# A two-layer graph network: the relation layer with 480 sorted tiles, eight gathered tiles a step, and source rows that come out of the matmul already turned

## The chip, the cores and the metric

The kernel runs on one core of one Trainium2 chip. The metric is the device time in microseconds (us) of one execution; lower is better. Engines are named as in the profile: PE is TensorE (PEld its weight loads), DVE is VectorE, ACT is ScalarE, POOL is GpSimd, and SP (SyncE) only issues DMAs.

## The reference

There are 6250 nodes with 128 features each and 200,000 edges, sorted by `dst`. The first layer is a two-stage weighted neighbour mean with dense layers and norms. The second layer, which the change touches, sums messages over typed edges (32 relations made from 8 bases):

```python
hsrc = h[src]
coef = w_comp[etype]
msg = jnp.zeros((hsrc.shape[0], weight.shape[2]), dtype=h.dtype)
for b in range(weight.shape[0]):
    msg = msg + hsrc @ weight[b] * coef[:, b][:, None]
msg = msg * norm
node_repr = jax.ops.segment_sum(msg, dst, num_segments=h.shape[0])
node_repr = node_repr + bias_param
return jax.nn.relu(node_repr)
...
x = _layernorm(x + _L0_gnn_ref(x, edge_index, edge_weight, L0_gnn_W1, L0_gnn_b1, L0_gnn_W2, L0_gnn_b2), axis=-1)
x = _layernorm(x + _L1_gnn_ref(x, src, dst, edge_type_32, edge_weight1, L1_gnn_weight, L1_gnn_w_comp, L1_gnn_bias_param), axis=-1)
```

## The kernel before

Up to about 2110 us the kernel builds a dense weighted adjacency in DRAM and multiplies it with the nodes in two layers of four passes. From then on it works on the relation layer. A tile is 128 edges. The kernel has two ways to get the rows `h[src]` of a tile onto the chip:

- **Gathered tiles** (the last 1568 - 428 = 1140). POOL issues one indirect DMA per tile (L803), which fetches 128 rows of 512 bytes from `x1_table` in DRAM. Ten tiles make a step, in two parts of four and six. The rows go into a ring of six parts, and a part may be fetched when the part four before it has been multiplied (`RECENT_UNITS = 4`).
- **Sorted tiles** (the first 428). While the dense passes run, their edges are scattered in DRAM (L781, one indirect DMA per tile) into 7 classes by source, 64 tiles per class. A group is four sorted tiles of one class, so there are 7 x 16 = 112 groups, one per step. The nodes of a class are 7 blocks of 128 rows that stay in SBUF as three bf16 parts (`XS` high and middle, `LOW`). DVE writes a one-hot matrix of 128 nodes by 512 edges for each of the 7 blocks (L1800). PE multiplies row parts (stationary) by one-hots (moving, 512 columns): 7 x 3 = 21 matmuls into PSUM bank 2 (L1304). What comes out is features by edges. ACT copies it to SBUF (L1013, `GT`), PE turns it with four transposes (L1339), and ACT copies it again (L1020, `G2`).

In either case the rows of a tile are then the stationary side of a matmul with a matrix of coefficient times place (`C`, 104 columns, L1330, for gathered tiles; `C2`, 336 columns, L1350, for sorted ones, called "wide"). DVE adds the results to two rings of sums (L1821, L1830). The coefficients come from four relation groups marked by ACT (L978 to L987), a few small matmuls on PE (L1287, L1291) and a copy by ACT (L996). Half of the wide matrices are then made by ACT (16 instructions, L1006), the other half by DVE (L1792).

Whenever 128 nodes are complete, 8 matmuls with the basis weights follow (L1369, "a block"; 51 of them, in 46 of the 114 steps). They share PSUM bank 7 with the coefficients and wait for the copy L996. Twelve result chunks and one rest are transposed, added to the residual and normalized on the way.

The order of each engine is written out by hand, step by step. PE in a step: part 0 of the gathered tiles, then source matmuls of the group two steps ahead in seven portions, and between them the transposes of the next group, wide 0 and 1, the coefficients of two steps ahead, blocks if any, wide 2 and 3, and part 1 of the gathered tiles. `UNITS` lists the users of a ring of six PSUM banks in that order. All of it is unrolled; nothing is decided at run time.

Of the kernel before, what the change touches and what calls it, by code (L numbers as in the profile page):

```python
# [5 lines left out]
P = 128  # L6
# [30 lines left out]
STEP_TILES = 10  # L37
# [3 lines left out]
RECENT_UNITS = 4  # L41
# [3 lines left out]
REGION = 428  # L45
CLASSES = 7
CLASS_BLOCKS = NBLK // CLASSES
CLASS_TILES = 64
PER = 4
# [139 lines left out]
def scatter_after(t):  # L189
    return FIRST_SCATTER + t * 2 // 3  # L190


def rows_until(half):
    return sum(PARTS_OF_STEP[n % 2][1] - PARTS_OF_STEP[n % 2][0] for n in range(half % HELD_UNITS, half + 1, HELD_UNITS))

# [5 lines left out]
def marked_to(step):  # L201
    return 2 * (step + 1) + groups_to(step)
# [34 lines left out]
def regular(nc, flag, x, src, dst, etype, w, w1, lin1, b1, lin2, b2, Wrel, wcomp, brel, out):  # L237
    with ExitStack() as ctx:
# [45 lines left out]
        arena = sb("arena", [P, 23680])  # L284
# [51 lines left out]
        GT = [unused[:, j * 512:(j + 1) * 512] for j in range(2)]  # L336
# [14 lines left out]
        MEMB = h1_flat[:, 4672:4672 + CLASSES * REGION // 2].bitcast(BF16).rearrange("p (k t) -> p k t", t=REGION)  # L351
# [4 lines left out]
        LATER_h = cut(20480, REGION // 2).bitcast(BF16)  # L356
        SPILL = cut(16832, REGION)
# [8 lines left out]
        TABLE2 = cut(16832, GROUPS * PER)[0:1, :].bitcast(I32)  # L366
        PARTS = range(TYPED)
        TOTALS = cut(23664, 14).bitcast(BF16)[:, 0:CLASSES * TYPED].rearrange("p (k h) -> p k h", h=TYPED)
# [94 lines left out]
        s_turned = sem("sources_turned_copied")  # L463
# [65 lines left out]
        def messages_of(c):  # L529
# [3 lines left out]
            return HR_MIXED if sum(OUT_CHUNKS[c]) > LAST_S + 1 else HR_SORTED  # L533

# [18 lines left out]
        def _(sp):  # L553
# [63 lines left out]
            def types_spread(s):  # L617
# [12 lines left out]
                for t in range(4):  # L630
# [3 lines left out]
                    sp.dma_start(to[:, 0:n, :], bass.AP(etype.tensor, tile * P, [[0, RELS], [4 * P, n], [1, P]])).then_inc(s_etb[s % 2], 16)  # L634
# [172 lines left out]
        def _(act):  # L807
# [165 lines left out]
            def relations(s):  # L973
                if s >= 2:
                    act.wait_ge(s_coef, s - 1)
                full, last = STEP_TILES // 4 * P, STEP_TILES % 4 * RELS
                act.wait_ge(s_etb[s % 2], 64 * (s // 2 + 1) + (16 if s == STEPS - 1 else 0))
                nc.scalar.activation(RELT[s % 2][:, 0:full], ETB[s % 2][:, 0:full], ACT.Square, bias=rel_of[:, 0:1]).then_inc(s_apart, 1)  # L978
                nc.scalar.activation(RELT[s % 2][0:last, full:full + P], ETB[s % 2][0:last, full:full + P], ACT.Square, bias=rel_of[0:last, 0:1]).then_inc(s_apart, 1)
# [5 lines left out]
                nc.scalar.activation(RELT[s % 2][0:last, full:full + P], RELT[s % 2][0:last, full:full + P], ACT.Relu, scale=-1.0, bias=ones[0:last, 0:1]).then_inc(s_rel, 1)  # L985
# [73 lines left out]
            turned_copied(0)  # L1059
# [3 lines left out]
            for s in range(OUT_AT[-1] + 3):  # L1063
                if KEPT_CHUNK + s < len(CHUNKS):
                    halved(KEPT_CHUNK + s)
                if s + 1 < GROUPS:
                    turned_copied(s + 1)
# [15 lines left out]
        def _(pe):  # L1083
# [114 lines left out]
            def members_ranked():  # L1198

                pe.wait_ge(s_memb, 1)  # L1200
                pe.wait_ge(s_xtc, TBLK)
                for j in range(CLASSES):
                    for h in PARTS:
                        n = min(P, REGION - h * P)
                        last = nc.tensor.matmul(bank(7, 1, 256 + h * CLASSES + j)[0:n, :], MEMB[:, j, h * P:h * P + n], ones_h[:, 0:1], start=True, stop=True)
                last.then_inc(s_tot, 1)

            def columns_ranked(r):
# [4 lines left out]
                for i, j in enumerate(range(3 * r, min(3 * r + 3, CLASSES))):  # L1213
                    nc.tensor.matmul(bank(4 + i, REGION), LATER_h[:, 0:P], MEMB[:, j, :], start=True, stop=False)
# [1903 lines left out]
```

## Time and profile before

| | us |
|---|---|
| median of 3 runs | 4145.14 (4141.42 to 4150.01) |
| profiled execution | 4141.53 |
| span of the profile | 4139.8 |
| from 0 to 2110 us: everything ahead of the relation layer's steps | 2110 |
| from 2110 to 4075 us: steps of the relation layer | 1965 |
| from there to the end | 65 |

In a row of the profile a group of instructions has its line, engine and operation, then what it writes and reads with the shape, and how often it was executed. A matmul of 32-bit numbers shows as two records. Behind a bracket stands the idle time of the engine before it, and what ended it: an instruction of another engine, "issue" if it was nothing that the profile shows, "remote" if a semaphore whose update can't be put down to an instruction.

### The profile page before, as it was taken

To read this page: it belongs to the slowest core of one execution; us is meant where nothing else is said; L and a number is where in the kernel's file an instruction comes from. 1 tells how busy PE (TensorE), PEld (TensorE's weight loads), DVE (VectorE), ACT (ScalarE), POOL (GpSimd) and SP (SyncE) were. 2 spreads that over 40 slices of the span, in tenths; PEclk is the share of its full clock that TensorE was granted. 3 is DMA by queue.
4 is the path that set the end of the run, shared out by engine and by line. 5 is a ranking of instruction groups with operands and counts; after the bars stand their busy time and mean duration, and the time that the engine had idled before them with its cause. 6 is when DMAs were issued, how large, how long until landed. Compare 5 with 4: busy or idle time off the path is not lost.

```text
span 4139.8 us, 53669 instructions
## 1 busy us (share of the span) xinstructions
PE 3430.5 (83%) x16942; PEld 2332.7 (56%) x17077; DVE 2289.6 (55%) x4227; ACT 1751.9 (42%) x5244; POOL 2377.0 (57%) x2636
## 2 busy tenths in 40 slices
PE   3999999989999999999867777777777777777775
PEld 3889898865443445444345555555555555555554
DVE  7999999967866730221244444444454544454443
ACT  5999999940000000000144444444444434444332
POOL 6888888830178755554065545545565555565544
PEclk7999999999999999999988888888898888998888
DMA  6677777788799999999722222212222222222222
GB/s 186 193 205 207 204 207 208 205 255 271 240 262 276 263 273 291 277 277 289 232 66 56 58 53 61 60 47 59 64 64 59 60 57 55 60 66 57 53 58 45
DMA packets 532798, 618.53 MB, mean 149 GB/s; under 512 B 74011, under 2 KB 460127, under 8 KB 532399
## 3 DMA queue, kind: packets, MB, share of 16 engines
q1 hardware_dynamic: 478895, 528.52, 44.5%
q0 software_dynamic: 53616, 86.51, 8.3%
q8 instruction: 140, 2.29, 0.2%
q14 instruction: 147, 1.20, 0.1%
HBM read 445.83 MB, written 168.99 MB: 149 GB/s over the span
## 4 chain that ended last, share of the span: by engine, by line
PE 52%; ACT 20%; issue 13%; DMA 6%; DVE 5%; another core or an unknown queue 3%; POOL 1%; DVEq 0%; SPq 0%; ACTq 0%; POOLq 0%
PE PS L1252 20%; PE PS L1304 11%; ACT arena L851 10%; PE PS L1350 6%; DMA arena<-adjacency 5%; ACT arena L867 5%; PE PS L1330 5%; PE PS L1369 4%; ACT arena L1006 2%; PE PS L1291 2%; PE PS L1140 1%; PE PS L1339 1%; DVE arena L1464 0%; PE PS L1184 0%
## 5 line engine op out<-in xcount | busy, mean ns | idle before, releaser
L803 POOL DMA_INDIRECT arena<-x_table,rec x1140 | 1114.3, 977 | 936.3 <-PE PS L1330 546.4
L781 POOL DMA_INDIRECT sorted_records<-arena x428 | 510.2, 1192 | 544.2 <-PE PS L1252 435.7
L1140 PE MATMUL PS<-arena 128*98 128x128 f32 x6272 | 762.4, 278 | 47.0 <-ACT arena L867 12.3
L1140 PEld LDWEIGHTS PS<-arena 128*98 128x98 f32 x6272 | 707.8, 166 | 98.1 <-issue 51.4
L738 POOL TENSOR_SCALAR arena<-iota,H,arena 128x98 f32<-128x98 f32 x980 | 678.3, 705 | 90.3 <-PE PS L1140 87.5
L1830 DVE TENSOR_TENSOR arena<-arena,PS 128x336 f32 x448 | 226.0, 505 | 900.1 <-remote 337.7
L1304 PE MATMUL PS<-H,X 128*128 128x512 bf16 x1437 | 484.1, 412 | 170.3 <-issue 144.4
L851 ACT ACTIVATE arena<-arena 128x98 f32<-128x98 f32 x1568 | 598.9, 723 | 11.6 <-DVE arena L1544 11.6
L1252 PE MATMUL PS<-arena,X 128*128 128x512 f32 (+1 forms) x1274 | 540.4, 577 | 34.1 <-DMA arena<-adjacency 33.7
L1252 PE MATMUL PS<-arena,H 128*128 128x512 f32 (+1 forms) x1274 | 529.0, 571 | 13.7 <-DMA arena<-adjacency 13.4
L867 ACT ACTIVATE arena<-PS 98x1024 f32<-98x1024 f32 x392 | 534.1, 1362 | 12.1 <-remote 6.3
L1546 DVE TENSOR_TENSOR arena<-PS,H 128x2048 f32<-128x2048 f32 x196 | 447.2, 2281 | 0.0
L1725 DVE TENSOR_TENSOR arena<-arena 128x1536 f32<-128x1536 f32 (+1 forms) x192 | 344.1, 1792 | 150.7 <-DMA arena<-adjacency 144.3
L1330 PE MATMUL PS<-arena 128*128 128x104 f32 x2280 | 332.9, 286 | 110.6 <-issue 109.7
L1252 PEld LDWEIGHTS PS<-arena,X 128*128 128x128 f32 x1274 | 238.1, 192 | 315.4 <-issue 200.1
L1006 ACT ACTIVATE arena<-XT 128x42 f32<-128x42 f32 x1792 | 407.8, 322 | 0.1
L1330 PEld LDWEIGHTS PS<-arena 128*128 128x128 f32 x2280 | 323.9, 205 | 145.9 <-issue 116.8
L1252 PEld LDWEIGHTS PS<-arena,H 128*128 128x128 f32 x1274 | 239.1, 190 | 292.0 <-issue 215.0
L1304 PE MATMUL PS<-H,arena 128*128 128x512 bf16 x780 | 323.5, 415 | 5.9 <-issue 5.7
L1350 PE MATMUL PS<-arena 128*128 128x336 f32 x896 | 323.1, 487 | 0.6 <-issue 0.6
L996 ACT ACTIVATE XT<-PS 128x112 f32<-128x112 f32 (+1 forms) x114 | 30.2, 265 | 675.0 <-remote 668.5
L1304 PEld LDWEIGHTS PS<-H,X 128*128 128x128 bf16 x1568 | 145.9, 104 | 299.0 <-issue 238.6
(261 smaller groups left out, 3456.4 us busy)
## 6 DMA issues: line engine op xcount, KB each, us to landing
arena<-adjacency SPq DMA_DIRECT2D x294, 768.0 KB
adjacency<-arena SPq DMA_DIRECT2D x196, 784.0 KB
arena<-adjacency SPq DMA_DIRECT2D x98, 832.0 KB
arena<-x_table,rec POOLq DMA_INDIRECT x1140
XT<-sorted_source_rows SPq DMA_DIRECT2D x112, 128.0 KB
arena<-in_edge_type SPq DMA_DIRECT2D x226, 48.0 KB
arena<-in_edge_type SPq DMA_DIRECT2D x226, 32.0 KB
XT<-sorted_relations SPq DMA_DIRECT2D x448, 8.0 KB
```

Source lines behind the costliest of these rows:

```text
L738: last = nc.gpsimd.tensor_scalar(S1[:, r, :], iota[:, 0:M1], K1T[:, v:v + 1], WWT[:, v:v + 1], ALU.is_equal, ALU.mult)
L781: pool.indirect_dma_start(rec2_d, bass.IndirectOffsetOnAxis(ap=SLOT[:, t:t + 1], axis=0), R4[:, t, :], None).then_inc(s_scat, 16)
L803: pool.indirect_dma_start(G[:, step % HELD_STEPS * STEP_TILES + j, :], None, x1_d, bass.IndirectOffsetOnAxis(ap=SRC[:, t:t + 1], axis=0)). ...
L851: nc.scalar.activation(S1[:, r, :], S1[:, r, :], ACT.Copy, scale=WWT[:, v:v + 1]).then_inc(s_wa, 1)
L867: nc.scalar.activation(ST[0:M1, n % 3, q * GROUP * P:(q + 1) * GROUP * P], PS[0:M1, q * GROUP * P:(q + 1) * GROUP * P], ACT.Copy).then_inc ...
L1006: made = nc.scalar.activation(C2[i % 2][:, c, b, :], PLACE2[:, c, :], ACT.Copy, scale=COEF[i % 2][:, at:at + 1])
L1140: last = nc.tensor.matmul(bank(2 * q + j // 4, P, j % 4 * P)[0:M1, :], S1[:, r, :], S2[:, r, :], start=True, stop=True)
L1252: last = nc.tensor.matmul(bank(bank0 + c, nb * P), (X, H1)[l][:, k, :], AB[n % 4][:, off:off + nb * P], start=(k == 0), stop=(k == NBLK - 1))
L1304: last = nc.tensor.matmul(bank(2), rows_part, ST2[i % 2][:, j, :], start=(j == 0 and a == 0), stop=(j == CLASS_BLOCKS - 1 and a == 2))
L1330: last = nc.tensor.matmul(bank(UNIT_BANKS[n % RING_BANKS], BASIS, (j - first) // PAIR * BASIS), G[:, s % HELD_STEPS * STEP_TILES + j, :], ...
L1350: nc.tensor.matmul(bank(UNIT_BANKS[n % RING_BANKS], WIDE_BASIS), G2[i % 2][:, c, :], C2[i % 2][:, c, :, :].rearrange("p b j -> p (b j)"), ...
L1546: nc.vector.tensor_tensor(S2[:, whole, :], bank(4, P).unsqueeze(1).to_broadcast([P, BATCH, P]), each(K2T, n).to_broadcast([P, BATCH, P]), ...
```

## The change

More tiles are sorted and fewer gathered: `REGION` goes from 428 to 480, `CLASS_TILES` from 64 to 72, so there are 7 x 18 = 126 groups. A step has eight gathered tiles (four and four) in place of ten. That makes (1568 - 480) / 8 = 136 steps in place of 114, and 1088 gathers in place of 1140. A part may now be fetched when the part five before it is done. There are still 51 blocks, now in 47 steps.

The source matmul is turned round: the one-hot of 128 nodes by 128 edges is stationary, and the 128 columns of a row part move. The result is edges by features, so the transposes (L1339), their copy (L1020) and their place in `UNITS` go; ACT's one copy writes `G2` directly. A group takes 4 x 7 x 3 = 84 matmuls of 128 columns in place of 21 of 512. They stand in four portions of 21 in the step in place of seven portions of 3. With eight tiles the relation marks of the two tiles left over (L979, L985, and a matmul on 64 partitions) go too.

The rest of the diff moves buffers for the larger sort, splits one DVE subtraction in two, and spreads 480 scatters over the same dense passes (3/5 pass-steps each in place of 2/3).

```diff
-STEP_TILES = 10
+STEP_TILES = 8
 PARTS_OF_STEP = [(0, 4), (4, STEP_TILES)]
...
-RECENT_UNITS = 4
+RECENT_UNITS = 5
...
-REGION = 428
+REGION = 480
...
-CLASS_TILES = 64
+CLASS_TILES = 72
...
 for step in range(STEPS):
-    if step == 0:
-        UNITS.append((0, "turn", 0))
     UNITS.append((step, "tile", 0))
-    if step + 1 < GROUPS:
-        UNITS.append((step + 1, "turn", 0))
...
-    return FIRST_SCATTER + t * 2 // 3
+    return FIRST_SCATTER + t * 3 // 5
...
             def sources_copied(i):
                 act.wait_ge(s_gs, i + 1)
                 if i >= 2:
-                    act.wait_ge(s_u, UNIT[i - 2, "turn", 0] + 1)
-                nc.scalar.activation(GT[i % 2], bank(2), ACT.Copy).then_inc(s_gc, 1)
-
-            def turned_copied(i):
-                n = UNIT[i, "turn", 0]
-                act.wait_ge(s_u, n + 1)
-                if i >= 2:
                     act.wait_ge(s_u, UNIT[i - 2, "wide", PER - 1] + 1)
-                nc.scalar.activation(G2[i % 2].rearrange("p t c -> p (t c)"), bank(UNIT_BANKS[n % RING_BANKS]), ACT.Copy).then_inc(s_turned, 1)
+                nc.scalar.activation(G2[i % 2].rearrange("p t c -> p (t c)"), bank(2), ACT.Copy).then_inc(s_gc, 1)
...
-            def sources(i, j):
+            def sources(i, c):
                 first = group_of(i) // ROUNDS_SORTED * CLASS_BLOCKS
-                if j == 0:
+                if c == 0:
                     pe.wait_ge(s_st2, i + 1)
                     if i:
                         pe.wait_ge(s_gc, i)
...
-                    last = nc.tensor.matmul(bank(2), rows_part, ST2[i % 2][:, j, :],
-                                            start=(j == 0 and a == 0), stop=(j == CLASS_BLOCKS - 1 and a == 2))
-                if j == CLASS_BLOCKS - 1:
+                for j in range(CLASS_BLOCKS):
...
+                    for a, rows_part in enumerate((XS[:, first + j, 0, :], XS[:, first + j, 1, :], LOW[:, first + j, :])):
+                        last = nc.tensor.matmul(bank(2, D, c * D), ST2[i % 2][:, j, c * P:(c + 1) * P], rows_part,
+                                                start=(j == 0 and a == 0), stop=(j == CLASS_BLOCKS - 1 and a == 2))
+                if c == PER - 1:
                     last.then_inc(s_gs, 1)
...
                 if ahead:
                     sources(s + 2, 0)
-                if s + 1 < GROUPS:
-                    sources_turned(s + 1)
-                if ahead:
-                    sources(s + 2, 1)
                 if s < GROUPS:
                     wide_summed(s, 0)
                     wide_summed(s, 1)
                 if ahead:
-                    sources(s + 2, 2)
+                    sources(s + 2, 1)
                 if s + 2 < STEPS:
                     coefficients(s + 2)
-                if ahead:
-                    sources(s + 2, 3)
                 for n in events_in(s - 1):
                     block_multiplied(n)
                 if s < GROUPS:
                     wide_summed(s, 2)
                     wide_summed(s, 3)
                 if ahead:
-                    sources(s + 2, 4)
+                    sources(s + 2, 2)
                 if s < STEPS:
                     tiles_summed(s, 1)
                 if ahead:
-                    sources(s + 2, 5)
-                    sources(s + 2, 6)
+                    sources(s + 2, 3)
```

The first place is PE in a step, from the end of one portion of sources past the coefficients to part 1 of the gathered tiles and on. L1304 and L1300 are the source matmuls, L1287/L1291 and L1282/L1286 the coefficients, L1369 a block, L1350 and L1336 the wide sums, L1330 the gathered tiles. Before:

```order
L1304 MATMUL PS<-H,arena 128x512
L1287 MATMUL PS<-wcd,XT 128x32
L1291 MATMUL PS<-wcd,arena 128x32 x2
L1291 MATMUL PS<-wcd,arena 128x16
L1304 MATMUL PS<-H,X 128x512 x2
L1304 MATMUL PS<-H,arena 128x512
L1369 MATMUL PS<-XT,Wr 128x128 x8
L1350 MATMUL PS<-arena 128x336 x2
L1304 MATMUL PS<-H,X 128x512 x2
L1304 MATMUL PS<-H,arena 128x512
L1330 MATMUL PS<-arena 128x104 x6
```

Now, in a step without a block. The last two rows are the first of 14 such rows in a portion of 21 matmuls, behind which part 1 follows:

```order
L1300 MATMUL PS<-X,H 128x128 x2
L1300 MATMUL PS<-arena,H 128x128
L1282 MATMUL PS<-wcd,XT 128x32
L1286 MATMUL PS<-wcd,arena 128x32 x2
L1336 MATMUL PS<-arena 128x336 x2
L1300 MATMUL PS<-X,H 128x128 x2
L1300 MATMUL PS<-arena,H 128x128
```

Between the coefficients and part 1 there were 6 source matmuls of 512 columns; now there are 21 of 128. Between part 0 and the coefficients there were 9 source matmuls and 4 transposes; now there are 42 source matmuls.

The second place is ACT in a step with a block: L1020 and L1013 are the copies of the turned and of the unturned rows, L978 to L987 the relation marks, L996 the coefficients' copy, L1039 and L1044 belong to the block, L1006 is ACT's half of the wide matrices. Before:

```order
L1020 ACTIVATE arena<-PS 128x512
L978 ACTIVATE arena<-arena,rel_of 128x256
L979 ACTIVATE arena<-arena,rel_of 64x128
L982 ACTIVATE XT<-XT,rel_of 128x128
L984 ACTIVATE arena<-arena,ones 128x256
L985 ACTIVATE arena<-arena,ones 64x128
L987 ACTIVATE XT<-XT,ones 128x128
L996 ACTIVATE XT<-PS 128x112
L1039 ACTIVATE H<-PS,bcol 128x128
L1044 ACTIVATE XT<-zero 128x8x128
L1006 ACTIVATE arena<-XT 128x42 x16
L1013 ACTIVATE rec<-PS 128x512
```

Now (L1018 is the one copy, L985 to L992 the marks, L1001 the coefficients' copy, L1011 the wide matrices):

```order
L985 ACTIVATE H<-arena,rel_of 128x256
L988 ACTIVATE XT<-XT,rel_of 128x128
L990 ACTIVATE H<-H,ones 128x256
L992 ACTIVATE XT<-XT,ones 128x128
L1001 ACTIVATE XT<-PS 128x96
L1037 ACTIVATE H<-PS,bcol 128x128
L1042 ACTIVATE XT<-zero 128x8x128
L1011 ACTIVATE arena<-XT 128x42 x16
L1018 ACTIVATE arena<-PS 128x512
```

Three ACT instructions a step are gone; the order of the others is the same.

## Rows read from the trace of the kernel before

**Rows 1.** Stages: us, busy time by engine (count), granted TensorE clock, DMA share, GB/s.
```profile
0.00:2110.00 2110.00, 1935.34 (x9416) 1263.25 (x9419) 1352.88 (x1371) 914.75 (x2369) 1286.30 (x1520) 0.97 0.82 238
2110.00:4075.00 1965.00, 1467.63 (x7350) 1044.50 (x7482) 915.64 (x2789) 830.56 (x2850) 1071.43 (x1097) 0.87 0.23 58
3041.00:3044.20 3.20, 3.00 (x14) 3.03 (x15) 0.00 (x0) 0.10 (x1) 0.00 (x0) 0.50 0.00 0
```
**Rows 2.** Who waits: the copy L996 and the gathers L803 by source line.
```profile
L996 ACT ACTIVATE XT<-PS x114: 238/265/267, 2075.2 to 4085.2; 128x112 f32<-128x112 f32 x112, 128x80 f32<-128x80 f32 x2
  remote: 668.5, 108
L803 POOL DMA_INDIRECT arena<-x_table,rec x1140: 941/947/1607, 2074.0 to 4101.3; - x190
  PE PS L1330: 546.4, 90
```
**Rows 3.** POOL in order of time: start us, us, what; idle before it.
```profile
3011.39 1.10 POOL L803 DMA_INDIRECT arena<-x_table,rec  x1 [3.01 <-PE PS L1330]
...
3022.97 0.94 POOL L803 DMA_INDIRECT arena<-x_table,rec  x1 [0.30 <-issue]
3026.33 0.94 POOL L803 DMA_INDIRECT arena<-x_table,rec  x1 [2.42 <-remote]
...
3038.27 0.94 POOL L803 DMA_INDIRECT arena<-x_table,rec  x1 [0.30 <-issue]
3048.09 0.95 POOL L803 DMA_INDIRECT arena<-x_table,rec  x1 [8.87 <-PE PS L1330]
...
3059.44 0.95 POOL L803 DMA_INDIRECT arena<-x_table,rec  x1 [0.31 <-issue]
3063.03 0.95 POOL L803 DMA_INDIRECT arena<-x_table,rec  x1 [2.64 <-PE PS L1330]
```
**Rows 4.** ACT in order of time, the same steps.
```profile
3025.84 0.27 ACT L996 ACTIVATE XT<-PS 128x112 f32<-128x112 f32 x1 [6.74 <-remote]
3040.83 0.27 ACT L996 ACTIVATE XT<-PS 128x112 f32<-128x112 f32 x1 [4.95 <-remote]
3062.53 0.26 ACT L996 ACTIVATE XT<-PS 128x112 f32<-128x112 f32 x1 [7.44 <-remote]
```
**Rows 5.** PE in order of time, one step after a block.
```profile
3041.20 3.52 PE L1369 MATMUL PS<-XT,Wr 128*128 128x128 f32 x16 [3.92 <-issue]
...
3051.96 1.29 PE L1350 MATMUL PS<-arena 128*128 128x336 f32 x4
3053.09 0.59 PE L1304 MATMUL PS<-H,X 128*128 128x512 bf16 x2
...
3053.88 0.93 PE L1291 MATMUL PS<-wcd,H 128*128 128x32 f32 x6
...
3057.18 1.19 PE L1330 MATMUL PS<-arena 128*128 128x104 f32 x9
3058.84 0.35 PE L1330 MATMUL PS<-arena 128*128 128x104 f32 x1 [0.47 <-issue]
3060.95 0.25 PE L1330 MATMUL PS<-arena 128*128 128x104 f32 x1 [1.76 <-issue]
3062.40 0.33 PE L1330 MATMUL PS<-arena 128*128 128x104 f32 x1 [1.20 <-issue]
```
**Rows 6.** DVE, the same step: the sums of wide 0.
```profile
3057.55 0.51 DVE L1830 TENSOR_TENSOR arena<-arena,PS 128x336 f32 x1 [4.86 <-PE PS L1350]
```
**Rows 7.** The first long row of gathers: POOL, ACT and PE.
```profile
2098.13 0.95 POOL L803 DMA_INDIRECT arena<-x_table,rec  x1 [0.30 <-issue]
...
2102.83 0.60 ACT L1013 ACTIVATE rec<-PS 128x512 f32<-128x512 f32 x1 [6.13 <-remote]
...
2089.82 0.38 PE L1304 MATMUL PS<-H,arena 128*128 128x512 bf16 x1
...
2103.91 0.63 PE L1304 MATMUL PS<-H,X 128*128 128x512 bf16 x1 [12.84 <-issue]
```
**Rows 8.** Small bf16 matmuls of the sort: ns min/median/max, first and last start us.
```profile
L1205 PEld LDWEIGHTS PS<-ones_h,H x28: 95/97/99, 1005.3 to 1007.4; 128*128 128x128 bf16 x21, 128*44 128x44 bf16 x7
```

More of the change, by code:

```diff
@@ L189, in scatter_after, with types_loaded @@
 def scatter_after(t):
-    return FIRST_SCATTER + t * 2 // 3
+    return FIRST_SCATTER + t * 3 // 5
 def rows_until(half):
     return sum(PARTS_OF_STEP[n % 2][1] - PARTS_OF_STEP[n % 2][0] for n in range(half % HELD_UNITS, half + 1, HELD_UNITS))
+def types_loaded(step):
+    tiles = [range(REGION + n * STEP_TILES, REGION + (n + 1) * STEP_TILES) for n in range(step % 2, step + 1, 2)]
+    return sum(min(4, len([t for t in ts if t < WHOLE])) + (WHOLE in ts) for ts in tiles)
 def groups_to(step):
@@ L201, in marked_to @@
 def marked_to(step):
-    return 2 * (step + 1) + groups_to(step)
+    return step + 1 + groups_to(step)
 def wraps_to(step, ring):
@@ L533, in messages_of, with members_of @@
             return HR_MIXED if sum(OUT_CHUNKS[c]) > LAST_S + 1 else HR_SORTED
+        def members_of(j):
+            part = 0 if j in MEMB_PARTS[0] else 1
+            return MEMB[part][:, j - MEMB_PARTS[part][0], :]
         def ring_block(ring, b):
@@ L975, in relations @@
                     act.wait_ge(s_coef, s - 1)
[L976 to L977 removed]
+                full = STEP_TILES // 4 * P
+                act.wait_ge(s_etb[s % 2], 16 * types_loaded(s))
                 nc.scalar.activation(RELT[s % 2][:, 0:full], ETB[s % 2][:, 0:full], ACT.Square, bias=rel_of[:, 0:1]).then_inc(s_apart, 1)
[L979 removed]
                 if s < GROUPS:
@@ L1058, in _ @@
             sources_copied(0)
-            turned_copied(0)
             wide_weighted(0)
@@ L1204, in members_ranked @@
                         n = min(P, REGION - h * P)
-                        last = nc.tensor.matmul(bank(7, 1, 256 + h * CLASSES + j)[0:n, :], MEMB[:, j, h * P:h * P + n], ones_h[:, 0:1], start=True, stop=True)
+                        last = nc.tensor.matmul(bank(7, 1, 256 + h * CLASSES + j)[0:n, :], members_of(j)[:, h * P:h * P + n], ones_h[:, 0:1], start=True, stop=True)
                 last.then_inc(s_tot, 1)
@@ L1213, in columns_ranked @@
                 for i, j in enumerate(range(3 * r, min(3 * r + 3, CLASSES))):
-                    nc.tensor.matmul(bank(4 + i, REGION), LATER_h[:, 0:P], MEMB[:, j, :], start=True, stop=False)
+                    nc.tensor.matmul(bank(4 + i, REGION), LATER_h[:, 0:P], members_of(j), start=True, stop=False)
                     for h in PARTS:
@@ L1332, in tiles_summed @@
                 last.then_inc(s_u, 1)
-            def sources_turned(i):
-                n = UNIT[i, "turn", 0]
-                unit_bank_free(n)
-                pe.wait_ge(s_gc, i + 1)
-                for c in range(PER):
-                    last = nc.tensor.transpose(bank(UNIT_BANKS[n % RING_BANKS], P, c * P), GT[i % 2][:, c * P:(c + 1) * P], ident[:])
-                last.then_inc(s_u, 1)
             def wide_summed(i, c):
@@ L1387, in _ @@
             for i in range(2):
-                for j in range(CLASS_BLOCKS):
-                    sources(i, j)
-                if i == 0:
-                    sources_turned(0)
+                for c in range(PER):
+                    sources(i, c)
             pe.wait_ge(s_zero, 2)
@@ L1600, in members @@
             def members():
-                nc.vector.tensor_tensor(MEMB, GE[:, 0:CLASSES, :], GE[:, 1:CLASSES + 1, :], ALU.subtract).then_inc(s_memb, 1)
+                for part, ks in enumerate(MEMB_PARTS):
+                    nc.vector.tensor_tensor(MEMB[part], GE[:, ks[0]:ks[-1] + 1, :], GE[:, ks[0] + 1:ks[-1] + 2, :], ALU.subtract).then_inc(s_memb, 1)
             def ranks(r):
```

41 lines of the change are left out of this document (18 added, 23 removed).

## The prediction

> **What bounds the kernel now.** I read the stages first, then the wait list, then one engine after the other over a few steps. The stages [rows 1] put 1965 of the 4140 us into the relation layer's steps. PE is busy there for 1468 us, POOL for 1071, DVE and ACT for less: no engine is full. The wait list [rows 2] names two waits. ACT waits 668 us in 108 places for the coefficients (6.2 us each), and POOL 546 us in 90 places for gathered tiles.
>
> The order of time shows how these hang together. POOL issues its ten gathers in one row, from 3011.39 to 3022.97, 3026.33 to 3038.27, 3048.09 to 3059.44 [rows 3]: 12.2 to 12.9 us with the last one's 0.95. The copy L996 starts at 3025.84, 3040.83 and 3062.53 [rows 4], that is 1.92, 1.62 and 2.14 us after the end of the last gather. But PE's records have the coefficients of that last step done by about 3054.8 [rows 5]: ACT gets the word 7.7 us later. Wide 0 is the same: the first two of the four records at 3051.96 end near 3052.7, and DVE adds it at 3057.55 [rows 6]. So while POOL issues gathers, word of PE's work is held up, and what has piled up is let go some 2.1 us after the row's end. The first row of gathers says it most plainly: it ends at 2099.08, PE's last source matmul was recorded at 2089.82, ACT copies the result at 2102.83, and PE, which waits for that copy, stands for 12.84 us [rows 7].
>
> PE runs ahead meanwhile, but not without end. In the step of rows 5 it gets to the ninth of twelve records of part 1, then takes one every one or two us until 3062.40. From behind wide 0 to that ninth record I count 2 + 3 + 8 + 3 + 4 + 3 + 9 = 32 matmuls (by the order of the step), with their weight loads 64 instructions. I read this as a queue of 64 that is full because its head isn't let go.
>
> So a step takes: a row of gathers, 2.1 us, and what PE still has to do before part 1 is done and POOL may start the next row. Without a block hardly anything is left to do: from 3011.39 to 3026.33 it is 14.9 us, and 14.9 again from 3048.09 to 3063.03. With a block PE stands until the copy L996 has run, and then the block, wide 2 and 3, sources and part 1 follow: 3026.33 to 3048.09 is 21.8 us [rows 3]. With 46 such steps of 114 the sum is 68 x 14.9 + 46 x 21.8 = 2016 us; the rows give 1965 for 112 steps, and two more at 15 make 1995. I take 1995.
>
> **The change part by part.** *Gathers*: 1088 in place of 1140. The row of a step shrinks from ten to eight: 7 x 1.25 + 0.95 = 9.7 us [rows 3] (the distance is 11.35 / 9 = 1.26 from 3048.09 to 3059.44, 1.29 two rows of gathers earlier; I take 1.25). The word is let go 11.9 us after the row's start in place of 14.4. That is 2.5 us a step gained, in 114 steps; but there are 22 steps more.
>
> *PE's sources*: 84 pairs of load and matmul in place of 21. The trace has no such pair. From below: 512 columns take 0.22 us in full clock (two records at 3053.09 in 0.59 with the tail of the last), a quarter is 0.054. From above: the next load comes only after the last, 0.097 [rows 8]. The 28 pairs of rows 8 with one column take 2.1 / 27 = 0.078 us each including switches between loads of 128 and 44 columns. I take 0.06, since a load can lie beside the matmul before it. A quarter of the sources is 21 x 0.06 = 1.26 us (1.13 to 2.0), the group 5.0 in place of 4.5 + 0.4 for the transposes. As busy time this is nothing.
>
> As instructions it is much: 168 in place of 42 + 8. In the held-up time PE got from part 0 past wide 0 with its word, and 64 instructions further. Now, behind part 0 come 42 instructions of sources, 8 of wide 0 and 1, 42 of sources, 6 x 2 of coefficients. Of these about 20 go in the first us after part 0 as long as word passes, 14 more trickle (about what rows 5 and 6 leave: 24 instructions between part 0 and wide 0's word), and 64 are queued: 98 of 104. The coefficients are just not all in when the word is let go. What is left then is on the path: 0.4 for them, wide 2 and 3 with 1.13 (the distance 3051.96 to 3053.09 for two), a quarter of sources with 1.26, part 1 with 4 x 0.22 = 0.88, and 0.3 until POOL starts: 11.9 + 4.0 = 15.9 us. In full clock; but PE has stood for some 5 us by then, and after 3.9 us of standing the next 3.2 us ran at 0.50, the 1.2 GHz level [rows 1, 5]. That adds up to 1.7. If more instructions pass early than I count, up to 2 us of it goes. I take 16.0 us for a step without a block, where it was 14.9 with two tiles more.
>
> *Steps with a block*: PE stands until the copy in any case. 11.9 + 0.4, then 0.37 until the block starts (3040.83 to 3041.20), the block with 3.5 at half clock [rows 5], then 1.13 + 1.26 + 0.88 + 0.3: 19.8 us. The same sum for before, 14.4 + 0.37 + 3.5 + 1.13 + 0.65 + 1.3 + 0.3 = 21.7, agrees with the 21.8 that the rows show.
>
> *ACT* loses three instructions a step (a copy of 0.6 and two marks); it waits 6.2 us a step, so nothing comes of it. If that cover were gone, it would be 1.4 us a step. *POOL looking five parts ahead*: POOL isn't late for PE, and this moves no word from PE. At nothing; below, a few us if a late part was ever waited for. *The wait of the source copy for wide 3 of two steps before*: long done. *DVE* has two tiles less and one-hots as before; at nothing. *The sort* with 12% more tiles lies beside the adjacency's loads (DMA share 0.82 in the first 2110 us); 0 to +5 us, I take 0. *The prologue* has two groups of sources at 5.0 in place of 4.5, the second of which no longer fits the queue while the first row of gathers runs: 0 to +5, I take 3.
>
> Sum: 89 x 16.0 + 47 x 19.8 = 1424 + 931 = 2355, against 1995: +360. On the profiled execution's 4141.5 that is 4501 and with the prologue 4504; the median shown is 3.6 above that execution. I say 4505.
>
> The Trainium skill, page "TensorE: Matmul & The Clock Gate", section "Back-to-back issue gap", puts a stream of weight load and matmul with 128 columns at about 81 ns a pair, more than the columns alone. No row here has such a stream; the 78 ns per pair that rows 8 give with one column does not contradict it. By the page the quarter on the path would take 1.7 in place of 1.26, and 136 x 0.44 = 60 us more would be estimated.
>
> **The rivals.** *A, the forecast*, as above: with the unknown terms 4350 to 4650 (step without block 14.9 to 17.3, with block 19.4 to 20.6).
>
> *B, the hold-up stays but the queue doesn't bind*: 64 instructions aren't the limit, or far more pass early. Then the step without a block is 11.9 + 0.7 = 12.6 and with one 19.5: 89 x 12.6 + 47 x 19.5 = 2038, +43, about 4190. For it: PE's stalls in part 1 are a small part of the step now. Against it: the count of 64 fits the stalls of rows 5.
>
> *C, faster*: the hold-up isn't the gathers' but PE's own, for instance that of the 512-column matmuls and transposes which go. Place: between part 0 and the coefficients of every step. Then POOL's eight gathers, 10.0 us, and PE's work bound the step: tiles 1.8, sources 5.0, wide 2.3, coefficients 0.7, a share of the block 0.35 x 1.8: 10.4 us. With the turnaround of 0.3 and blocks that still wait it is some 12.3: 136 x 12.3 = 1673, -320: 3825; half of it, 3985, if the hold-up only shrinks. It decides once the mean step is under 1995 / 136 = 14.7 us. For it: between 2110 and 4075 PE holds 1468 us of work, and in none of 108 places [rows 2] do the records show PE late with what the copy L996 waits for. Against it: the release follows the end of the gathers by 1.6 to 2.1 us whether the row started early or late, and the stall of 12.84 us came with no transpose in it.
>
> *D, the clock falls for good*: PE stands in each step so long that all after the release is at half clock, and the pairs take 0.1: steps of 18 and 21 us, 2590, +600: 4740.
>
> **How the numbers follow.** A 0.50, B 0.20, C 0.23, D 0.07. B spreads from 4120 to 4350 and holds a little of "same" and "faster". Within 0.2% (8 us, about what a measurement of this kernel can tell from no change) lies 0.03, faster 0.24, slower 0.73. The range leaves out the lower part of C, and D: 3970 to 4650. The forecast's own range is 4350 to 4650.
>
> **What would show it.** Right: rows of eight gathers with 0.3 us between them; the copy L1001 about 2.1 us after the last gather's end and idle for 4 us or more before; PE stalls put down to "issue" in the second portion of sources, before the coefficients; the distance from row to row near 16 without a block and near 20 with one; a lower granted clock than 0.87. Wrong: L1001 starting in the midst of a row of gathers (C), or part 1 recorded before the release (B), or pairs of L1300 more than 0.1 us apart in full clock.

## The result, and the profile after

The changed kernel takes 4635.93 us (median of 8 runs, 4620.38 to 4654.47) against 4148.81 us for the kernel before (8 runs, 4141.42 to 4151.83). The ratio is 1.118, 95% interval 1.1159 to 1.1201. The forecast was 4505 us with a range from 3970 to 4650.

The stages of the changed kernel, in the columns of [rows 1]: length, busy time by engine (count), granted clock, DMA share, GB/s.

```profile
0.00:2110.00 2110.00, 1926.73 (x9415) 1259.90 (x9416) 1344.59 (x1351) 902.71 (x2331) 1330.06 (x1560) 0.97 0.82 237
2110.00:4560.00 2450.00, 1811.75 (x15209) 1501.54 (x15208) 984.92 (x3091) 813.02 (x2895) 1020.13 (x1051) 0.79 0.19 47
```

Nearly all the added time is in the steps, and the granted clock there fell from 0.87 to 0.79. A *row* is a step's gathers, issued one behind the other; its start is the start of its first gather. The account of 486.5 us (span 4626.3 against 4139.8), by the gathers' starts: the first gather comes 21.1 us later (2095.11 against 2074.01). From there to the first regular row it is 45.2 us in place of 41.0. From row to row it is 2448.8 us over 132 distances in place of 1979.6 over 111, which is 469.2 more. From the last row to the end it is 8.0 less (37.2 in place of 45.2).

The wait list of the changed kernel: who waited for whom, us in total, times, longest.

```profile
POOL arena L810 <- PE PS L1324: 1130.8, 127, 15.2
ACT XT L1001 <- PE PS L1286: 1014.6, 114, 10.1
PEld PS L1300 <- issue: 711.4, 1134, 7.9
DVE arena L1808 <- remote: 684.9, 111, 7.2
```

POOL's wait for part 1 doubled from 546 us [rows 2]. ACT's wait for the coefficients is now put down to PE, because they are executed late. New is the third line: PE stands before source loads, with "issue" as the reason.

One step without a block. POOL in order of time (start, us, what; idle before it):

```profile
3000.52 0.95 POOL L810 DMA_INDIRECT arena<-x_table,rec  x1 [8.49 <-PE PS L1324]
...
3009.52 0.94 POOL L810 DMA_INDIRECT arena<-x_table,rec  x1 [0.30 <-issue]
3019.63 0.94 POOL L810 DMA_INDIRECT arena<-x_table,rec  x1 [9.17 <-PE PS L1324]
```

PE in the same step:

```profile
3001.26 1.09 PE L1324 MATMUL PS<-arena 128*128 128x104 f32 x8
3002.61 0.27 PE L1300 MATMUL PS<-X,H 128*128 128x128 bf16 x2 [0.27 <-ACT arena L1018]
...
3003.78 1.35 PE L1336 MATMUL PS<-arena 128*128 128x336 f32 x4
...
3005.54 0.22 PE L1300 MATMUL PS<-arena,H 128*128 128x128 bf16 x1
3006.96 0.22 PE L1300 MATMUL PS<-X,H 128*128 128x128 bf16 x1 [1.21 <-issue]
3007.68 0.23 PE L1300 MATMUL PS<-X,H 128*128 128x128 bf16 x1 [0.50 <-issue]
...
3008.39 0.24 PE L1300 MATMUL PS<-X,H 128*128 128x128 bf16 x1 [0.43 <-issue]
3009.10 0.29 PE L1300 MATMUL PS<-X,H 128*128 128x128 bf16 x1 [0.47 <-issue]
...
3011.96 0.62 PE L1282 MATMUL PS<-wcd,XT 128*128 128x32 f32 x2 [0.43 <-issue]
3012.40 1.04 PE L1286 MATMUL PS<-wcd,arena 128*128 128x32 f32 x4
3013.25 2.59 PE L1336 MATMUL PS<-arena 128*128 128x336 f32 x4
...
3017.87 1.49 PE L1324 MATMUL PS<-arena 128*128 128x104 f32 x8
```

And the stretches of it by engine, in the columns of the stages:

```profile
3000.52:3005.50 4.98, 4.71 (x58) 4.07 (x55) 2.55 (x11) 2.09 (x5) 3.79 (x4) 1.00 0.34 84
3005.50:3012.00 6.50, 2.38 (x16) 1.07 (x13) 0.39 (x1) 0.00 (x0) 4.02 (x4) 0.73 0.25 65
3012.00:3019.60 7.60, 7.60 (x47) 6.52 (x48) 4.39 (x13) 3.79 (x17) 0.00 (x0) 0.56 0.00 0
```

The reader is to see three things. PE executes 21 sources, two wide matmuls and 9 sources behind part 0 and then stands. In the unit in which the prediction counted, where a 32-bit matmul is two records, that is 34 records and with their loads 68. It then gets on by one to four matmuls at a time, at 3006.96, 3007.68, 3008.39 and 3009.10, so every 0.71 to 0.72 us. And when all is let go (two of PE's semaphore updates at 11.50 and 11.54 us after the row's start), the rest of the step, 7.6 us, runs with a granted clock of 0.56, mostly at the 1.2 GHz level, while POOL does nothing.

### The profile page after: what moved, and what is told of

Its sections match the earlier page's. It is cut to its first block, busy times and chain, and to the rows that moved or that the text cites. A ratio compares the mean times of both kernels' runs of the same rounds, so it can differ in the third digit from the quotient of the medians.

```text
span 4626.3 us, 69849 instructions
## 1 busy us (share of the span) xinstructions
PE 3761.9 (81%) x24757; PEld 2783.2 (60%) x24757; DVE 2346.6 (51%) x4500; ACT 1719.0 (37%) x5236; POOL 2375.2 (51%) x2636
## 3 DMA queue, kind: packets, MB, share of 16 engines
q14 instruction: 153, 1.25, 0.1%
## 4 chain that ended last, share of the span: by engine, by line
PE 55%; ACT 17%; issue 15%; DMA 5%; another core or an unknown queue 4%; DVE 3%; POOL 1%; DVEq 0%; SPq 0%; POOLq 0%
PE PS L1300 18%; PE PS L1247 16%; ACT arena L858 9%; PE PS L1336 8%; ACT arena L874 5%; DMA arena<-adjacency 4%; PE PS L1355 4%; PE PS L1324 3%; PE PS L1286 2%; PE PS L1135 1%; ACT arena L1018 1%; ACT arena L1011 1%; PE PS L1282 1%; DVE arena L1441 0%
## 5 line engine op out<-in xcount | busy, mean ns | idle before, releaser
L810 POOL DMA_INDIRECT arena<-x_table,rec x1088 | 1056.7, 971 | 1469.3 <-PE PS L1324 1130.8
L1300 PE MATMUL PS<-X,H 128*128 128x128 bf16 x7056 | 807.6, 233 | 354.1 <-issue 325.7
L1300 PEld LDWEIGHTS PS<-X,H 128*128 128x128 bf16 x7056 | 614.6, 106 | 538.6 <-issue 518.9
L1300 PE MATMUL PS<-arena,H 128*128 128x128 bf16 x3528 | 713.3, 234 | 162.5 <-issue 162.3
L788 POOL DMA_INDIRECT sorted_records<-arena x480 | 565.3, 1178 | 512.5 <-PE PS L1247 387.2
L1300 PEld LDWEIGHTS PS<-arena,H 128*128 128x128 bf16 x3528 | 371.0, 105 | 193.3 <-issue 192.5
L1001 ACT ACTIVATE XT<-PS 128x96 f32<-128x96 f32 (+1 forms) x136 | 34.0, 250 | 1180.2 <-PE PS L1286 1014.6
L1011 ACT ACTIVATE arena<-XT 128x42 f32<-128x42 f32 x2016 | 459.0, 322 | 0.0
L1336 PE MATMUL PS<-arena 128*128 128x336 f32 x1008 | 447.5, 578 | 4.8 <-DVE arena L1808 2.4
L1799 DVE TENSOR_TENSOR XT<-XT,PS 128x104 f32 x544 | 142.6, 262 | 595.7 <-PE PS L1324 361.2
```

The lines of the kernel that those rows point to most:

```text
L788: pool.indirect_dma_start(rec2_d, bass.IndirectOffsetOnAxis(ap=SLOT[:, t:t + 1], axis=0), R4[:, t, :], None).then_inc(s_scat, 16)
L810: pool.indirect_dma_start(G[:, step % HELD_STEPS * STEP_TILES + j, :], None, x1_d, bass.IndirectOffsetOnAxis(ap=SRC[:, t:t + 1], axis=0)). ...
L1011: made = nc.scalar.activation(C2[i % 2][:, c, b, :], PLACE2[:, c, :], ACT.Copy, scale=COEF[i % 2][:, at:at + 1])
L1300: last = nc.tensor.matmul(bank(2, D, c * D), ST2[i % 2][:, j, c * P:(c + 1) * P], rows_part, start=(j == 0 and a == 0), stop=(j == CLASS_B ...
L1336: nc.tensor.matmul(bank(UNIT_BANKS[n % RING_BANKS], WIDE_BASIS), G2[i % 2][:, c, :], C2[i % 2][:, c, :, :].rearrange("p b j -> p (b j)"), ...
```

## The experiments

In the tables below the ratio is to the kernel before on the same chip, whose median there was 4090 to 4187 us. Steps are the distances from row to row of the profiled run in us, on average (about 87 without a block and 45 with one at eight gathers, 67 and 44 at ten).

**Which part of the change costs.** First, the kernel before with the sources turned round alone, and the reverse, the new sizes with the sources as they were.

```diff
# turned_only, in the kernel before
-                for j in range(CLASS_BLOCKS):
-                    sources(i, j)
+                for c in range(PER):
+                    sources(i, c)
# and sources(), sources_copied(), UNITS and the step's order as in the changed kernel
```

> The kernel before with one part of the change: sources turned round (84 pairs of 128 columns in four portions of 21, no transposes, no second copy), but still 114 steps of ten gathers, 112 groups, parts four back. Forecast's theory (word of PE's instructions is held up while a row of gathers runs, and 64 instructions is all that PE gets ahead): the word is let go 14.5 us after the row's start, and then, as in the changed kernel, some 1 us of coefficients, 2.4 of wide sums, 2.2 of sources and 2.0 of part 1 are left: steps of about 21 us without a block and 23 with one, in all about 4600 us, i.e. most of the slowdown or more. Rival (the smaller steps are what costs, the turned sources are cheap): near 4150 to 4200 us.

```diff
# sizes_only, in the changed kernel: sources(), their transposes and copies
# and the step's order as in the kernel before; sizes stay
 STEP_TILES = 8
 RECENT_UNITS = 5
 REGION = 480
 CLASS_TILES = 72
```

> The changed kernel with the sources as before (21 matmuls of 512 columns in seven portions, four transposes, two copies), but 136 steps of eight gathers, 126 groups, parts five back. Forecast's theory: the queue of 64 doesn't bind, steps are 12.5 us without a block (row 9.9, 2.1 until the word is let go, 0.3 to 0.5) and 19.5 with one: 89 x 12.5 + 47 x 19.5 = 2029, in all 4150 to 4200 us. Rival (the smaller steps are what costs): 4400 us or more.

| | ratio (95%) | step without block | with block |
|---|---|---|---|
| kernel before | 1 | 15.1 | 22.0 |
| changed kernel | 1.118 (1.1159 to 1.1201) | 17.6 | 20.5 |
| turned_only | 1.1176 (1.1136 to 1.1216) | 20.9 | 23.0 |
| sizes_only | 0.9835 (0.9792 to 0.9877) | 12.4 | 17.4 |

The turned sources are the whole slowdown; the sizes alone bring 1.65%. Both fell on the side of the forecast's theory, turned_only with the 21 and 23 us a step that were said. Sizes_only came out below its 4150 because a step with a block takes 17.4 us and not 19.5: the block starts 11.8 us after the row (median) and takes 3.0 us in place of the 3.5 that I had. Here is POOL in that run (first and last gather of one row without a block, first of the next), and then ACT's copies of the coefficients:

```profile
3025.51 0.94 POOL L816 DMA_INDIRECT arena<-x_table,rec  x1 [2.25 <-remote]
...
3034.66 1.06 POOL L816 DMA_INDIRECT arena<-x_table,rec  x1 [0.30 <-issue]
3037.48 0.94 POOL L816 DMA_INDIRECT arena<-x_table,rec  x1 [1.77 <-PE PS L1341]
```

```profile
3025.05 0.25 ACT L1007 ACTIVATE XT<-PS 128x96 f32<-128x96 f32 x1 [5.50 <-remote]
3037.02 0.25 ACT L1007 ACTIVATE XT<-PS 128x96 f32<-128x96 f32 x1 [4.18 <-remote]
```

The copy starts 11.51 us after the row of eight that began at 3025.51. In the kernel before it was 3062.53 - 3048.09 = 14.44 after a row of ten [rows 3, 4]. That is 1.44 us for each gather in both, where POOL issues one each 1.25 us.

**Does the number of instructions count, or their kind?** Only a third of the pairs:

```diff
-                    for a, rows_part in enumerate((XS[:, first + j, 0, :], XS[:, first + j, 1, :], LOW[:, first + j, :])):
+                    for a, rows_part in enumerate((XS[:, first + j, 0, :],)):
```

> The changed kernel with 28 source pairs of 128 columns a group in place of 84 (only the high bf16 part of the rows is multiplied; the middle and the low part are left out). Theory 'the number of instructions against the queue of 64': 28 pairs are about as many as the 21 of 512 columns and four transposes of before, so steps come out as in the run with the sizes alone (12.0 to 12.5 us without a block, 17 to 18 with one), 3950 to 4050 us. Rival (short pairs with 128 columns or the one-hots as weights cost by their kind): over 4200 us.

4158.63 us in one run, ratio 0.993, between the two. The steps without a block did what the count says: 12.4 on average, as in sizes_only, with the same pairs that took 17.6 when there were 84. Those with a block took 18.9 in place of the expected 17 to 18. The granted clock from 2200 to 3400 us was 0.76, where sizes_only had 0.92: PE has less to do, stands longer before a block (3.6 us against 3.0), and the block then takes 3.55 us against 3.04 (medians). Count decides whether PE gets through; the clock takes part of the gain back.

**Is it the gathers at all?** They are replaced by a memset of the tile, in the changed kernel and in the version with the old sources.

```diff
-                pool.indirect_dma_start(G[:, step % HELD_STEPS * STEP_TILES + j, :], None, x1_d,
-                                        bass.IndirectOffsetOnAxis(ap=SRC[:, t:t + 1], axis=0)).then_inc(s_gath[n % HELD_UNITS], 16)
+                nc.gpsimd.memset(G[:, step % HELD_STEPS * STEP_TILES + j, :], 1.0).then_inc(s_gath[n % HELD_UNITS], 16)
```

> The changed kernel with each gather replaced by a memset of the tile by POOL (the gathered rows are left out, so the sums of the gathered edges aren't the reference's). Theory 'the gathers hold the word up': PE never stalls for room, L1001 follows the coefficients by under 0.5 us, steps are bound by PE's own work, some 10.5 us, in all about 3650 us. Rival C (PE's own small matmuls or their number hold it up): steps stay at 15 to 19 us, over 4200 us.

> The version with the new sizes and the old sources (21 of 512 columns, four transposes, two copies) with each gather replaced by a memset of the tile by POOL (the gathered rows are left out). It shows what the turned sources cost or bring where nothing is held up: the changed kernel without gathers took 0.855 of the time before. Theory 'PE's busy time is near the same, 4.9 against 5.0 us a step, the transposes' detour over ACT adds waits': 0.855 to 0.87. Rival 'the short pairs are slower on PE by themselves': 0.83 to 0.845.

3497.92 us (0.8552) and 3557.59 us (0.8572), one run each. From 2200 to 3400 us of no_gathers:

```profile
2200.00:3400.00 1200.00, 1167.08 (x13495) 1053.86 (x13492) 862.16 (x2729) 707.37 (x2556) 161.12 (x900) 1.00 0.14 34
```

PE is full at full clock, and a step takes 9.5 us (12.1 with a block; the old sources 9.7 and 11.5), less than the 10.5 that I expected. So on PE the two ways to make the sources cost nearly the same. Rival C's premise, that PE's own work is what holds its word up, falls.

**Is it any transfer by POOL?** The same bytes by a plain load:

```diff
+                pool.dma_start(G[:, step % HELD_STEPS * STEP_TILES + j, :], x1_d[0:P, :]).then_inc(s_gath[n % HELD_UNITS], 16)
```

> The changed kernel with each gather replaced by a plain load of the same size, issued by POOL too (always the first 128 rows of the table: the rows gathered by index are left out). Theory 'it is the indexed gather, whose 128 row addresses POOL turns into descriptors, that holds word up': no hold-up, steps of 10 to 12 us, 3550 to 3800 us. Rival 'any DMA that POOL issues, or the traffic of 64 KB a tile, holds it up': steps of 16 to 19 us, 4300 to 4600 us.

3590.18 us, ratio 0.8575, steps of 9.6 and 12.6 us. POOL:

```profile
3006.69 4.24 POOL L810 DMA_DIRECT2D arena<-x_table  x8 [5.58 <-PE PS L1323]
```

Eight loads of 64 KB go out in 4.24 us, more than twice as dense as the gathers, and every semaphore update of PE, DVE and ACT in the steps (1083, 2368 and 1121) followed its instruction's end within 0.15 us. It is the gather by index, not the traffic.

**A pause in the row.** POOL does small memsets, each waiting for the last, after the fourth gather:

```diff
+        idle = sb("idle", [P, 432])
+        s_idle = sem("paused")
...
+                if j == 3:
+                    for _ in range(7):
+                        pool.wait_ge(s_idle, paused)
+                        nc.gpsimd.memset(idle[:], 0.0).then_inc(s_idle, 1)
+                        paused += 1
```

> The changed kernel with a pause of about 3.5 us on POOL (seven small memsets, each waiting for the one before) between the fourth and the fifth gather of each row. Theory 'a row of gathers holds the word up, and 2.1 us after its end it is let go': the word passes in the pause at about 6.8 us, PE gets on by another 30 matmuls, and nothing is left after the end of the row: steps of 15.5 us, in all about 4300 us. Theory 'it is the number of gathers in flight or in a step, not the row': steps of 22 us (18.7 and 3.5), about 5050 us.

4177.69 us, ratio 1.021 in place of 1.118: a row takes 3.6 us longer (median), and the steps without a block get 3.2 us shorter (14.4; 17.1 with a block, where it was 20.5). That is 15.3 us a step on average, where I expected 15.5. Here is the pause:

```profile
3009.27 1.08 POOL L813 DMA_INDIRECT arena<-x_table,rec  x1 [0.30 <-issue]
3010.35 3.92 POOL L818 MEMSET idle<- 128x432 f32 x7
3014.43 0.95 POOL L813 DMA_INDIRECT arena<-x_table,rec  x1 [0.16 <-issue]
```

**The same time spread out.** The memset behind every gather (condition `True`, one memset of 432 columns), then with 8 and with 280 columns.

> The changed kernel with one small memset by POOL (some 0.5 us) behind every gather, so that a row of eight takes as long as in the run with one pause, but has no long stop. Theory 'POOL must stop for longer than the 2 us that word takes behind the last gather': nothing is let go between, the word comes 2.1 us after a row of some 14 us, steps of 18 us or more, 4550 to 4850 us. Theory 'how dense the gathers stand is what counts': word passes in between, steps of 14 to 15 us, 4150 to 4300 us.

> As pause_spread (the changed kernel with a memset by POOL behind every gather), but the memset has 8 columns in place of 432. Theory 'an instruction of POOL's between two gathers is enough': no hold-up, gathers about 1.35 us apart, steps of 10.8 us (12 with a block, where PE is the bound): 89 x 10.8 + 47 x 12 = 1525, ratio to before about 0.87. Theory 'the distance of the gathers counts, 1.25 us is too dense and 1.62 isn't': at 1.35 the hold-up is back in part: steps of 14 to 19 us, ratio 0.98 to 1.10.

> As pause_spread, with a memset of 280 columns in place of 432 behind every gather: some 0.33 us, so gathers about 1.44 us apart, between the 1.59 that held nothing up and the 1.26 that did. If word still passes freely at this distance: steps of 8 x 1.44 = 11.5 us, a little more with a block, 136 x 11.7 = 1590, ratio to before 0.89. If the limit lies above 1.44: words pass late, steps of 13 to 17 us, ratio 0.95 to 1.07.

| memset | median distance of gathers | ratio | step without, with block |
|---|---|---|---|
| none | 1.25 | 1.118 | 17.6, 20.5 |
| 8 columns | 1.26 | 1.1271 (1.125 to 1.1293) | 17.6, 20.6 |
| 280 columns | 1.46 | 1.0245 (1.0204 to 1.0286) | 13.8, 19.5 |
| 432 columns | 1.59 | 0.939 (one run) | 13.0, 12.9 |

The first theory for pause_spread, that POOL must stop for longer than 2 us, was wrong: there is no stop in it, and word passes. The second named steps of 14 to 15 us, and they are 13. POOL in it, and ACT's copy in the midst of a row:

```profile
3001.72 0.95 POOL L813 DMA_INDIRECT arena<-x_table,rec  x1 [0.16 <-issue]
3002.66 0.51 POOL L818 MEMSET idle<- 128x432 f32 x1
3003.34 0.95 POOL L813 DMA_INDIRECT arena<-x_table,rec  x1 [0.16 <-issue]
3004.29 0.48 POOL L818 MEMSET idle<- 128x432 f32 x1
```

```profile
3015.24 0.25 ACT L1009 ACTIVATE XT<-PS 128x96 f32<-128x96 f32 x1 [9.96 <-PE PS L1294]
```

The tiny memset hides in the 0.30 us that lie between two gathers anyway, the distance stays 1.26, and nothing is gained: an instruction in between isn't enough. With 280 columns:

```profile
3008.13 0.95 POOL L813 DMA_INDIRECT arena<-x_table,rec  x1 [0.17 <-issue]
3009.08 0.35 POOL L818 MEMSET idle<- 128x280 f32 x1
3009.59 0.95 POOL L813 DMA_INDIRECT arena<-x_table,rec  x1 [0.17 <-issue]
...
3018.09 0.39 POOL L818 MEMSET idle<- 128x280 f32 x1
3020.57 0.95 POOL L813 DMA_INDIRECT arena<-x_table,rec  x1 [2.10 <-PE PS L1332]
```

The distance is just above 1.44, and word still comes mostly at the row's end: the copy starts 12.0 us after the row's start, 0.55 after its end in place of 1.6. Of PE's instructions that ended more than 3.5 us into a row, only 24 of 553 had their update within 0.15 us. With a memset between, the change lies somewhere between 1.46 and 1.59 us.

**Do the blocks of the kernel before wait for the same thing?** The kernel before with nothing but the 432-column memset behind every gather:

> The kernel before, changed only by the memset of 432 columns that POOL does behind every gather. Theory (dense gathers hold word up in the kernel before too, and that is what its blocks wait for): gathers 1.60 us apart, every step is bound by POOL's ten gathers, 16.1 us with or without a block, in place of 15.1 and 22.0: 114 x 16.1 = 1835 against 1995, ratio 0.96. Rival (in the kernel before the blocks wait for ACT or DVE): steps without a block grow by 1 us and those with one stay at 22: ratio 1.01 to 1.03.

4006.13 us, ratio 0.9573 (0.9544 to 0.9601). Steps are 16.2 us without a block and 16.2 with one, where they were 15.1 and 22.0. The kernel before carried the same loss; it stood in its blocks.

**A way round it by order alone.** On sizes_only, the coefficients directly behind part 0:

```diff
                 if s < STEPS:
                     tiles_summed(s, 0)
+                if s + 2 < STEPS:
+                    coefficients(s + 2)
                 if ahead:
                     sources(s + 2, 0)
...
-                if s + 2 < STEPS:
-                    coefficients(s + 2)
```

> The version with the new sizes and the old sources (sizes_only), and on PE the coefficients of two steps ahead directly behind part 0 of the gathered tiles in place of behind wide 1 and two portions of sources. Theory: their word passes before the hold-up begins, ACT copies them 3 us into the row, and a block no longer waits for the end of the row; steps without a block stay at 11.9 us, those with one fall from 18.2 to 12 to 14 us: 46 x 5 = 230 us less, about 3800 us. Rival (a block waits for something else that comes as late, or the word is held up anyway): 3980 to 4030 us.

3994.16 us, ratio 0.955 (0.9521 to 0.9578), 2.9% better than sizes_only. Steps with a block fell from 17.4 to 15.1 us, not to 12 to 14: the copy now runs in the row, typically some 8 us after its start and not 3, so PE's word is still held in part. The gain is half of what I expected. In 24 of 47 blocks PE wasn't idle before the block; in 21 it stood until the copy was done. This is one of those, in a row that began at 3711.49:

```profile
3713.22 0.33 PE L1298 MATMUL PS<-wcd,XT 128*128 128x32 f32 x2
3713.39 0.61 PE L1302 MATMUL PS<-wcd,H 128*128 128x32 f32 x4
...
3720.27 0.95 POOL L816 DMA_INDIRECT arena<-x_table,rec  x1 [0.30 <-issue]
3720.71 0.23 ACT L1007 ACTIVATE XT<-PS 128x96 f32<-128x96 f32 x1
3721.03 3.33 PE L1380 MATMUL PS<-XT,Wr 128*128 128x128 f32 x14 [2.88 <-issue]
```

PE's coefficients are done at 3714.00 and ACT copies them 6.7 us later, yet the block, which needs that copy, starts 0.09 us after it. Over the 21 blocks the median is 0.10 us, and 13 of them start before the row's end. So in the midst of a row ACT's word to PE passed at once where PE's word to ACT had been late.

## Why the prediction was right, and where it was short

**The hold-up while gathers run, and its release.** Right in kind, and shown by no_gathers, direct_loads and the pauses. The rule "2.1 us after the row's end" was a coincidence of ten gathers. What fits the releases in every run but the one with 280 columns is that each gather takes 1.44 us of something that PE's word has to pass, while POOL issues one each 1.25 us: the backlog is gone after 1.44 us times their number. The medians of the release, from the row's start, are 5.9 us for four (pause_in_row), 11.5 for eight (changed kernel, sizes_only, tiny_memset) and 14.5 for ten (before). For the twenty of the first row, which I had put at its end plus 2 to 4 us, it is this in the changed kernel, POOL and then ACT:

```profile
2095.11 1.04 POOL L810 DMA_INDIRECT arena<-x_table,rec  x1 [22.28 <-DMA x_table<-arena]
...
2119.26 0.95 POOL L810 DMA_INDIRECT arena<-x_table,rec  x1 [0.30 <-issue]
```

```profile
2123.92 0.60 ACT L1018 ACTIVATE arena<-PS 128x512 f32<-128x512 f32 x1 [26.47 <-remote]
```

2123.92 - 2095.11 = 28.8 = 20 x 1.44, and before 2102.83 [rows 7] less the first gather's start at 2074.01 was the same 28.8. The transfers themselves don't set this: the last packet on the gathers' queue ended 26.3 us after that first start before (26.4 now), 2.5 us ahead of the copy. The 0.72 us at which PE gets on a little is half of 1.44. The picture of a backlog agrees with the distance of 1.59 us, where there is none, but not with 1.46: by it word should have passed there too, and the release came at 12.0 us. Nor does it say why, in coefficients_first, PE's word of some 2.5 us into the row passed at about 8. So 1.44 us is a description of dense rows and not the whole mechanism. For eight gathers I said 11.9, and it is 11.5: 0.4 us a step too much.

**The queue of 64.** Right in kind: the stall comes in the second portion of sources, as the prediction put it. Its count of 32 pairs takes a 32-bit matmul as two records. In that unit PE gets 34 records behind part 0 in 29 of the 87 steps without a block, 33 in 19 and 32 in 11; with a 32-bit matmul as one it would be two fewer each. So a limit near 64 instructions is shown, and exactly 64 isn't. The Trainium skill, page "TensorE: Matmul & The Clock Gate", section "Back-to-back issue gap", speaks of a 64-deep reorder window through which loads and matmuls are pipelined; the 32 to 34 pairs agree with it roughly. The twin is sizes_only, where the queue doesn't bind: its 12.4 us without a block is rival B's 12.6, which would have been right there for the sizes without the turned sources (B's 19.5 with a block would not: 17.4). Eight steps of the changed kernel show the edge: their row took 10.8 us in place of 9.9, the copy came at 12.0 us, some 1.2 after the row, and the step took 13.7 to 14.6 us.

**The pairs.** A portion of 21 in full clock ran from 3002.61 to 3003.78: 0.056 us each, loads included. I took 0.06. The Trainium skill's 81 ns a pair, in the same section, are not what this chip shows here; the measurement decides, and the 60 us more that it would have made were not there on that account. At the low level a pair takes 2.24 / 21 = 0.107.

**The step that was short: what is left after the release.** I had coefficients 0.4, wide 2 and 3 1.13, sources 1.26, part 1 0.88 and turnaround 0.3, in full clock, and named up to 1.7 more for the clock, which I set off against up to 2 us for instructions that pass early; only 0.1 of it went into the 16.0. Measured in the step shown, from 11.5: coefficients with the last source before them 1.23 (3012.02 to 3013.25), wide 2.38 (3013.25 to 3015.63), sources 2.24, part 1 and turnaround 1.76 (3017.87 to 3019.63). That is 7.61 in place of 3.97, about double, in a stretch with a granted clock of 0.56. The steps without a block came out at 17.6 on average in place of 16.0. Those with one came out at 20.5 in place of 19.8, since behind the block the clock was back. PE in the next step, with the block, wide 2 and 3 and the sources behind them:

```profile
3032.79 3.44 PE L1355 MATMUL PS<-XT,Wr 128*128 128x128 f32 x16 [0.39 <-issue]
3036.07 1.30 PE L1336 MATMUL PS<-arena 128*128 128x336 f32 x4
3037.20 0.28 PE L1300 MATMUL PS<-X,H 128*128 128x128 bf16 x2
```

The two wide sums take 1.13 us there (3036.07 to 3037.20), where they took 2.38 without a block. For the 87 and 45 distances the forecast's sum is 2283 us, measured 2449: 166 short, the most of it the clock as far as the step shown goes (wide 2.38 in place of 1.13, sources 2.24 in place of 1.17 at full clock). That is rival D's mechanism in part, at the price of the forecast's upper bound rather than at its 4740.

**The blocks.** Right in sign: shorter than before (20.5 against 22.0), so all the loss is in steps without a block and in their number.

**What I costed at nothing.** The sort of 480 tiles isn't free. The first gather came 21.1 us later than before; on one chip it came at 2079.7 us in sizes_only and at 2062.5 in turned_only, 17.2 later with 480 than with 428 tiles to sort. Its place I haven't looked for. The prologue gave 4.2 us more, 3 were said.

Together the forecast was 123 us short of the profiled difference (+363 against +486.5): 166 in the steps between rows, 21 ahead of the first gather and 1 in the prologue, less 65 at the end. There I had counted four whole steps beyond the distances, some 57 us more than the same count for the kernel before, and the stretch from the last row to the end got 8 us shorter. This miscount of 65 us happened to push the forecast the right way: that it came so near is to that extent luck. What stays open is what the 1.44 us of a gather by index are, and why a distance of 1.46 us isn't enough. Plain loads of the same size don't show them; gathers of fewer rows were not tried.

## What to carry to other kernels

Long rows of gathers by index from POOL, issued as fast as POOL can, held PE's semaphore updates back here until 1.44 us times their number after the row's start; with 1.6 us between them word passed, and the changed kernel, which looked bound by "PE waits", became 6% faster than the kernel before (one run) by doing more on POOL. While such a row runs, PE lives on the 64 or so instructions that it may be ahead, so it is the number of PE instructions in a step, not their time, that must be kept low: 84 short pairs and 21 long ones with the same busy time differed by 13% of the kernel's time. Measure what is left after a stall at the low clock level.

## What was not expected of the hardware

- A gather by index of 128 rows blocked PE's word for 1.44 us (4, 8, 10 and 20 in a row: 5.9, 11.5, 14.5 and 28.8 us), though POOL's own record of it is 0.95 us.
- The delay is shown for PE's word alone; ACT's passed within 0.10 us in the midst of rows in coefficients_first. In the kernel before, of 556 of PE's instructions that ended more than 3.5 us into a row, 35 had their update within 0.15 us; from 2.1 us behind the rows on, all 189 had. For DVE and ACT the trace can't tell: with gathers it lacks about half of their update records (before it has 1030 of 2160 and 619 of 1311 in the steps, in direct_loads all), in pause_spread too, where word passes. Those of theirs that it has within the rows came within 0.15 us.
- A weight load and matmul of 128 columns in bf16 ran every 0.056 us in full clock.
- The best of all was pause_spread, the changed kernel with the memset: 3931.04 us against 4186.59, ratio 0.939 in one run, so without an interval. It beats both kernels by far more than runs of one kernel differ (4175.11 to 4194.69 for the seven of before).
